# First attention: where the pieces of projections and transposes stand around the scores

### What does this kernel compute?

```python
B, L, D = x.shape                                  # 4, 512, 512
proj = x @ W_qkv
q, k, v = jnp.split(proj, (NQ * HD, (NQ + NKV) * HD), axis=-1)   # 32 query heads, 8 key heads, HD = 64
q = _apply_rope(q.reshape(B, L, NKV, QM, HD), cos, sin)
k = _apply_rope(k.reshape(B, L, NKV, HD), cos, sin)
attn = jnp.einsum('bqhmd,bkhd->bhmqk', q, k) * sm_scale
attn = jnp.where(mask, -jnp.inf, attn)             # masks the nearest 128 positions
w = jax.nn.softmax(jnp.concatenate([attn, sink], axis=-1), axis=-1)[..., :-1]
out = jnp.einsum('bhmqk,bkhd->bqhmd', w, v).reshape(B, L, NQ * HD)
x = _layernorm(x + out @ W_out)
```

### What does the change do?

The projection of keys and values is cut into four pieces of three products (steps 1 and 2, before and behind the scores) where it had four, four and four. That of the first query pair is cut into three of four (steps 4 and 5) where it had two of six. The transposes that spread the denominators move ahead of the scores of step 3, the transposes of v behind them; the first tile of the output projection moves behind the scores of step 5. On the other engines the instructions that go with these pieces move along: copies out of `M`, shuffles, rotations, the split of v and the normalising.

```diff
--- before.py
+++ after.py
@@ -361,29 +361,25 @@
                     pe.wait_ge(rope_in, NBLOCK * u + 3)
                     if b == B - 1:
                         pe.wait_ge(raw_lo, 3 * g + 3)
-                    project("kv", b + 1, 0, 4)
+                    project("kv", b + 1, 0, 3)
                 if st == 2 and this:
-                    project("kv", b + 1, 8, 12)
-                if st == 3 and this:
-                    pe.wait_ge(rope_in, NBLOCK * u + 4)
-                    stand(s, pe)
-                    transpose_v()
+                    project("kv", b + 1, 6, 9)
+                if st == 3 and before:
+                    if this:
+                        pe.wait_ge(rope_in, NBLOCK * u + 4)
+                    else:
+                        pe.wait_ge(o_norm, 2 * u - 1)
+                    pe.wait_ge(spread_done, 2 * u)
+                    transpose_spread()
                 if st == 4 and this:
-                    if before:
-                        pe.wait_ge(o_norm, 2 * u)
-                    else:
-                        pe.wait_ge(v_done, u + 2)
-                    project("q0", b + 1, 0, 6)
-                if st in (5, 6, 7) and before:
-                    if st == 5:
-                        if this:
-                            pe.wait_ge(rope_in, NBLOCK * u + 5)
-                        if b == 1:
-                            pe.wait_ge(raw_lo, 3 * g + 2)
-                        pe.wait_ge(o_lo, 2 * u)
-                    elif this:
+                    pe.wait_ge(v_done, u + 2)
+                    project("q0", b + 1, 0, 4)
+                if st == 5 and this:
+                    project("q0", b + 1, 8, 12)
+                if st in (6, 7) and before:
+                    if this:
                         pe.wait_ge(x_added, QT * (u - 1) + (1 if st == 6 else 3))
-                    t = {5: 0, 6: 1, 7: 3}[st]
+                    t = {6: 1, 7: 3}[st]
                     project_out(t, s.M[:] if this else s.S[:, t, :])
 
             def late_turn(g, b, st, before, this):
@@ -391,16 +387,25 @@
                 if st == 0 and this:
                     project("q1", b, 6, 12)
                 if st == 1 and this:
-                    project("kv", b + 1, 4, 8)
-                if st == 3 and before:
+                    project("kv", b + 1, 3, 6)
+                if st == 2 and this:
+                    project("kv", b + 1, 9, 12)
+                if st == 3 and this:
+                    if before:
+                        pe.wait_ge(o_norm, 2 * u)
+                    else:
+                        pe.wait_ge(rope_in, NBLOCK * u + 4)
+                    stand(s, pe)
+                    transpose_v()
+                if st == 4 and this:
+                    project("q0", b + 1, 4, 8)
+                if st == 5 and before:
                     if this:
-                        pe.wait_ge(v_done, u + 2)
-                    else:
-                        pe.wait_ge(o_norm, 2 * u - 1)
-                    pe.wait_ge(spread_done, 2 * u)
-                    transpose_spread()
-                if st == 4 and this:
-                    project("q0", b + 1, 6, 12)
+                        pe.wait_ge(rope_in, NBLOCK * u + 5)
+                    if b == 1:
+                        pe.wait_ge(raw_lo, 3 * g + 2)
+                    pe.wait_ge(o_lo, 2 * u)
+                    project_out(0, s.M[:] if this else s.S[:, 0, :])
                 if st == 6 and before:
                     if this:
                         pe.wait_ge(x_added, QT * (u - 1) + 2)
@@ -575,22 +580,22 @@
                     if st == 2 and this and b == B - 1:
                         weight_rest(3 * g + 4, raw_w[:, :, W_REST], wq[0][:, :, W_REST], wq[1][:, :, W_REST])
                     if st == 3 and this:
-                        rotate(NBLOCK * u + 3, half)
                         candidate(u, 3)
                         put_candidate(b, 3)
-                        rope_rest(NBLOCK * u + 3, half)
+                        rotate(NBLOCK * u + 3, half)
                     if st == 4:
                         if before:
                             o_rest(2 * u - 1, 1)
                         if this:
                             candidate(u, 4)
                             put_candidate(b, 4)
+                            rope_rest(NBLOCK * u + 3, half)
                     if st == 5 and this:
                         denominators(2 * u, 0)
-                        rotate(NBLOCK * u + 4, full)
                         candidate(u, 5)
                         put_candidate(b, 5)
                         spread_out(2 * u)
+                        rotate(NBLOCK * u + 4, full)
                     if st == 6 and this:
                         rope_rest(NBLOCK * u + 4, full)
                         candidate(u, 6)
@@ -704,21 +709,21 @@
                             nc.scalar.copy(pT[0][:, i, :], s.T[:, i, :]).then_inc(t_hi, 1)
                     if st == 0 and before:
                         o_split(2 * u - 2, 0)
-                    if st == 2 and this:
-                        rope_evacuate(NBLOCK * u + 3, None)
                     if st == 4 and before:
                         o_split(2 * u - 1, 1)
+                    if st == 5 and this:
+                        rope_evacuate(NBLOCK * u + 4, u + 2)
                     if this if st >= 1 else before:
                         exponentials(g, b, st, before)
                     if not this:
                         continue
                     if st == 0:
                         rope_evacuate(NBLOCK * u + 2, None)
-                    if st == 4:
-                        rope_evacuate(NBLOCK * u + 4, u + 2)
                     if st == 1:
                         rope_split(NBLOCK * u + 2, full)
-                    if st == 3:
+                    if st == 2:
+                        rope_evacuate(NBLOCK * u + 3, None)
+                    if st == 4:
                         rope_split(NBLOCK * u + 3, half)
                     if st == 6:
                         rope_split(NBLOCK * u + 4, full)
@@ -826,10 +831,10 @@
                             dve.wait_ge(t_hi, 2 * (STEPS * u + st - 3) + 1 + i)
                             nc.vector.tensor_tensor(pT[1][:, i, :], s.T[:, i, :], pT[0][:, i, :].bitcast(F32),
                                                     ALU.subtract).then_inc(t_lo, 1)
-                    if st == 3 and this:
-                        v_split(u + 1, (b + 1) % 2)
-                    if st in (5, 6, 7) and before:
-                        t = {5: 0, 6: 1, 7: 3}[st]
+                    if st == 3 and before:
+                        normalise(2 * u - 1)
+                    if st in (6, 7) and before:
+                        t = {6: 1, 7: 3}[st]
                         add_output(u - 1, b - 1, t, s.M[:] if this else s.S[:, t, :])
                     if this:
                         maximum(g, b, st)
@@ -843,8 +848,11 @@
                         reciprocals(2 * u - 1)
                     if st == 5 and this:
                         reciprocals(2 * u)
-                    if st == 3 and before:
-                        normalise(2 * u - 1)
+                    if st == 3 and this:
+                        rope_swap(NBLOCK * u + 3, half)
+                        v_split(u + 1, (b + 1) % 2)
+                    if st == 5 and before:
+                        add_output(u - 1, b - 1, 0, s.M[:] if this else s.S[:, 0, :])
                     if st == 6 and before:
                         add_output(u - 1, b - 1, 2, s.M[:] if this else s.S[:, 2, :])
                     if st == 7 and this:
@@ -860,15 +868,14 @@
                     if st == 1:
                         take_bit(1)
                     if st == 2:
-                        rope_swap(NBLOCK * u + 3, half)
                         select(u, 1)
                     if st == 3:
                         take_bit(2)
                     if st == 4:
-                        rope_swap(NBLOCK * u + 4, full)
                         select(u, 2)
                         take_bit(3)
                     if st == 5:
+                        rope_swap(NBLOCK * u + 4, full)
                         select(u, 3)
                     if st == 6:
                         select(u, 4)
```

### Where does the old version spend its time?

One profiled execution on the slowest core, in us unless ns is written; L12 is line 12 of the kernel. 1 busy time (PEld: TensorE's weight loads), 2 busy tenths in 40 slices (PEclk: granted clock), 3 DMA queues, 4 the chain that ended last, 5 costly groups with the idle time before them and its releaser, 6 DMA issues. The chain is left out here.

```text
span 2820.6 us, 38376 instructions
## 1 busy us (share of the span) xinstructions
PE 2494.2 (88%) x12364; PEld 1931.1 (68%) x12364; DVE 2018.4 (72%) x3277; ACT 1561.8 (55%) x3725; POOL 1237.0 (44%) x1100
## 2 busy tenths in 40 slices
PE   4899998999989999999985899996599999799997
PEld 3677776777767767677664666774477877588886
DVE  2788888888888888888884777766477767344544
ACT  2676777776777677676763332321476666342331
POOL 2766766666666566766663300000011211245443
PEclk9999999999999999999998999998699999899999
DMA  3212222122221221222212211112223322110000
GB/s 108 60 50 57 61 53 60 50 57 61 53 61 50 57 61 46 68 50 57 60 46 98 83 45 45 47 42 107 75 68 69 74 60 46 51 40 16 15 0 30
DMA packets 106868, 157.71 MB, mean 56 GB/s; under 512 B 14784, under 2 KB 52160, under 8 KB 105792
## 3 DMA queue, kind: packets, MB, share of 16 engines
q1 hardware_dynamic: 106688, 155.47, 20.5%
HBM read 59.86 MB, written 19.01 MB: 28 GB/s over the span
## 5 line engine op out<-in xcount | busy, mean ns | idle before, releaser
L827 DVE TENSOR_TENSOR b_pT_lo<-T,b_pT_hi 128x512 fp32r<-128x512 f32 x512 | 328.7, 682 | 85.3 <-ACT b_pT_hi L704 83.3
L780 DVE TENSOR_REDUCE b_mx<-S 128x2 f32<-128x1024 f32 x256 | 311.8, 1218 | 78.2 <-PE S L436 78.1
L673 ACT ACTIVATE b_probs<-S,b_nm 128x512 f32<-128x512 f32 x512 | 351.2, 700 | 0.0
L450 PE MATMUL T<-ident,b_probs 128*128 128x128 f32 x2048 | 273.2, 277 | 18.0 <-ACT b_probs L673 17.8
L704 ACT CAST b_pT_hi<-T 128x512 fp32r<-128x512 f32 x512 | 274.6, 587 | 21.3 <-PE T L450 15.8
L450 PEld LDWEIGHTS T<-ident,b_probs 128*128 128x128 f32 x2048 | 242.6, 143 | 63.8 <-ACT b_probs L673 32.5
L467 PE MATMUL O<-b_pT_hi,b_v 128*128 128x512 f32 x512 | 221.5, 433 | 27.2 <-DVE b_pT_lo L827 27.1
L502 POOL TENSOR_TENSOR b_rope_x<-b_rope_x,b_cos 128x512 f32<-128x512 f32 (+1 forms) x98 | 161.8, 1651 | 170.1 <-DVE b_rope_s L808 169.9
L1596 POOL TENSOR_TENSOR e_lo<-e_m,e_hi 128x512 fp32r<-128x512 f32 x32 | 41.2, 1286 | 385.4 <-ACT e_hi L1638 385.4
L467 PE MATMUL O<-b_pT_lo,b_v 128*128 128x512 f32 x512 | 205.6, 402 | 0.0
L436 PE MATMUL S<-b_kl,b_qs 128*128 128x512 f32 x512 | 182.4, 437 | 0.0
(11 more groups left out here) (254 smaller groups left out, 7205.2 us busy)
## 6 DMA issues: line engine op xcount, KB each, us to landing
b_qs<-b_rope_h SPq DMA_DIRECT2D x130, 128.0 KB, 2.3
b_qs<-b_rope_l SPq DMA_DIRECT2D x130, 128.0 KB, 2.3
d_q_raw<-in_w_ternary SPq DMA_DIRECT2D x96, 128.0 KB, 2.1
b_idx<-in_idx SPq DMA_DIRECT2D x33, 260.0 KB, 2.7
b_kh<-b_rope_h SPq DMA_DIRECT2D x66, 128.0 KB, 2.3
b_kl<-b_rope_l SPq DMA_DIRECT2D x66, 128.0 KB, 2.3
w<-b_wsel SPq DMA_DIRECT2D x32, 260.0 KB, 2.0
e_kh<-e_hi SPq DMA_DIRECT2D x64, 128.0 KB, 2.4
```

The source lines that it names most:

```text
L450: last = nc.tensor.transpose(s.T[:, i, P * t:P * (t + 1)], probs[:, head % 2, t, P * kt:P * (kt + 1)], s.ident[:])
L673: last = nc.scalar.activation(probs[:, h % 2, t, :], s.S[:, 2 * ((st - 1) % 2) + i, :], ACT.Exp, bias=nm[:, h % 2, t:t + 1], scale=SCALE, ...
L780: nc.vector.reduce_max(mx[:, st % 2, :], s.S[:, 2 * (st % 2):2 * (st % 2) + 2, :], AX.X).then_inc(mx_done, 1)
L827: nc.vector.tensor_tensor(pT[1][:, i, :], s.T[:, i, :], pT[0][:, i, :].bitcast(F32), ALU.subtract).then_inc(t_lo, 1)
```

### How fast was the old version?

| what | value |
|---|---|
| time, median of 3 runs | 2827.17 us (2822.68 to 2831.16) |
| profiled execution, own time | 2822.36 us |
| its span | 2820.6 us |
| TensorE products busy | 2494.2 us, 88% of the span |
| VectorE busy | 2018.4 us, 72% |
| ScalarE busy | 1561.8 us, 55% |
| GpSimd busy | 1237.0 us, 44% |
| mean granted TensorE clock | 0.966 |

### What was expected?

TensorE was taken to set the first attention's pace, so its waits were summed: about 1.5 us less and 1.1 us more, 0.4 us a unit, times 32 is 13 us, giving 2814 us, range 2784 to 2838.

### Did it help?

About level: a run takes 0.29% less time than it did.

The kernel after takes 2815.09 us (median of 20 runs, 2806.42 to 2819.62); the kernel before, run beside it, takes 2823.25 us (20 runs, 2812.64 to 2833.88). The ratio is 0.9971, with a 95% interval of 0.9960 to 0.9982: faster by 0.29%, about 8 us. The profiled execution of after took 2815.86 us and has a span of 2814.1 us, 6.5 us less than that of before.

What follows compares the result with a forecast made beforehand.

Steps and rivals of the forecast that it cites:

- within 0.3%: Whole kernel: the outcome class of a time within 0.3% of the kernel before, given a chance of 0.24.
- faster by over 0.3%: Whole kernel: the outcome class of a gain above 0.3%, given a chance of 0.52.
- The main cause that was given for it: First attention: TensorE sets the pace and its products only change places, so shorter TensorE waits bring the gain, 13 us.
- the sum, 0.4 us a unit times 32: First attention, 32 units: about 1.5 us less and 1.1 us more waiting a unit, in all 13 us gained.
- Step 2, the copy of the projection moved behind the exponentials: First attention: the next transposes find their probabilities ready, saving about 0.46 us a unit.
- Step 3, only 0.2 us gained: First attention: TensorE's longest wait, 1.7 us a unit, becomes one for the normalising; only some 0.2 us is gained.
- Step 4, a new wait of 0.5 us for the split of v: First attention: the query projection waits for the values' split, now behind the maximum and a shuffle, by estimate 0.5 us.
- Step 5, a new wait of 0.5 to 0.9 us because of GpSimd's later rotation: First attention: key rotation some 5 us later holds up query pair copy and output projection, by estimate 0.5 to 0.9 us.
- Steps 5 and 6, the waits for the low halves and for the sum into x partly covered: First attention: both waits, about 0.67 us each a unit, partly covered by an output projection behind the scores.
- The way to the other side: First attention, late steps: GpSimd's later rotation holds ScalarE 1.5 us rather than 0.7; the kernel ends near 2840 us.

### Why the prediction came true in its time, and where it was wrong

The time was forecast at 2814 us and measured at 2815.09 us. The forecast gain was 13 us from a start of 2827.17 us; the measured one is 8 us from 2823.25 us. At 0.29% it falls just within the class "within 0.3%", which had been given 0.24, and not in "faster by over 0.3%" with 0.52. The main cause that was given for it is wrong, and the cause that the runs show was not in it.

**What caused the outcome.** The kernel after is faster mainly because the falls of TensorE's clock cost it less. Through the first attention TensorE's clock falls to half (1.2 GHz) again and again, behind the gap in which TensorE waits in step 3. In the profiled execution of the kernel before this happened 10 times and in that of the kernel after 22 times, and yet it costs less after. With the clock held up by unused products in the gap, the kernel before alone came down to 2808.67 us and the kernel after to 2806.78 us (in two sets of runs), and 29 units of the attention took 1263.00 and 1262.07 us: at full clock the change is worth about 1 us. Without those products the 29 units take 1277.16 us before and 1271.84 us after, so the falls of the clock cost 14.2 and 9.8 us, and of the 5.3 us by which the kernels differ there 4.4 us are the clock's.

Where they cost less is seen in the traces. The stretches in 14 units of batches 0, 2 and 3 cost 0.4 us a unit, since TensorE, late from the slow stretch, no longer finds the wait for the copy of the query pair in step 5 (the step takes 5.24 to 5.38 us in place of 6.5 to 6.6). That makes them cheap; still they add, as in the kernel before only two such units lost 1.6 us each. What shrinks is the loss in batch 1, where seven units of either kernel have a stretch: 2.2 us a unit before, of which up to 0.4 us is a longer gap and not the clock, and 1.1 us after. There step 5 keeps its wait in six of the seven units. In batch 1 of the kernel after the gap lies ahead of the scores of step 3 and no longer behind them, and a wait of 0.41 us for the normalising, which the one unit at full clock has behind those scores, is gone or at most 0.21 us in the seven; why the stretch costs so much less there was not tested.

**The step that failed: the sum, 0.4 us a unit times 32, on the premise that TensorE sets the pace.** At full clock the gain is 0.02 us a unit (43.49 to 43.47). The sum took each of TensorE's waits as time won or lost, but they are not independent: at full clock, in batches 0 and 2, its waits add up to 2.96 us a unit before and 3.21 us after, in units of the same length. With the piece of the table lookup moved behind the subtraction of the rotated keys on GpSimd, the wait of 1.0 us in step 5 went away and steps 5 to 7 together took 17.4 us where they had taken 17.5; and with that subtraction put ahead of the one for the output, which then ended 2.2 us later, units at full clock became 1.1 us longer, though TensorE's work was the same. This points to VectorE, GpSimd and ScalarE as what sets the unit at full clock. Which loop of theirs closes from unit to unit was not settled by these runs.

**The granted clock was left out.** The prediction did not speak of it. It held the time by luck: 13 us were to come from waits. In its place about 6 us less were lost in units with a half-clock stretch (18.9 to 13.0 us in units 1 to 30, up to 2.8 us of it in longer gaps), the rest of the gain came at the ends of the attention, and the start lay 4 us below that of the forecast.

**Step 2, the copy of the projection moved behind the exponentials:** right for the wait. TensorE's wait for the probabilities went from 17.8 to 2.7 us over the attention.

**Step 3, only 0.2 us gained:** wrong for the wait, which grew from 1.19 to 1.91 us in batches 0 and 2. TensorE comes there earlier by what step 2 gains, but what it waits for ends hardly earlier, so that steps 1 to 3 together gain 0.2 us (14.94 to 14.74 us in batch 0) where 0.46 us for step 2 and 0.2 us for step 3 had been added up. That this longer gap would lower the clock in twice as many units was missed, and so was batch 1, where the spread transposes now wait up to 2.6 us for GpSimd (20.1 us in 8 units); a long wait for the split of v, up to 3.0 us, had stood there before.

**Step 4, a new wait of 0.5 us for the split of v:** wrong; that wait is 2.2 us in all, in four units.

**Step 5, a new wait of 0.5 to 0.9 us because of GpSimd's later rotation:** nearly right at full clock, 1.0 us. The rotation starts 5.0 us later, as forecast, and takes 4.15 us where about 4.5 us had been reckoned. The wait is missing in the units of batches 0, 2 and 3 with a half-clock stretch, and this is what makes those cheap.

**Steps 5 and 6, the waits for the low halves and for the sum into x partly covered:** more than that for these two (27.1 to 9.4 us, 21.0 us to none over the attention), but a wait for the sum into x of 0.3 to 0.5 us came up in step 7 (11.9 us), which had not been looked for.

**The way to the other side,** GpSimd's rotation holding ScalarE 1.5 us rather than 0.7: it held TensorE 1.0 us in step 5, and the outcome was not that. With the subtraction for the output moved later, which is the same mechanism made stronger, the kernel took 2863.88 us.

### What carries over to other kernels?

An engine that is busy 90% of the time need not set the pace: where removed waits come back at the next step at the same sum, look for the loop on the other engines. Compare units at the same granted clock before waits are added up, and the same units batch by batch before a gain is given a place; the clock can be held for this with unused products in the gap. Here the gaps of 1.6 to 3.0 us in TensorE's stream cost time through the clock behind them, and filling them with unused products made the kernel before 0.5% faster. When an instruction is moved in one engine's queue, as the subtraction that made the kernel after 1.8% slower, look for everything that stands behind it in the queues of those who wait for it.

### What did the runs show of the hardware?

TensorE's clock fell to half, 1.2 GHz, in or just behind gaps of 1.6 to 3.0 us in a stream whose other waits were about 1.0 us at most. In units 1 to 30 of the kernel before no stretch followed the 15 gaps of 1.2 us; two followed the seven of 1.6 us, and seven the eight of 2.4 to 3.0 us. In the kernel after eight followed the 15 gaps of 1.9 us, and 13 the 15 of 2.1 to 2.6 us. Six to eight unused products in the gap, 1.4 to 1.8 us of work, took the units with a stretch from 9 to none in one kernel and from 21 to one in the other.

The predicated copy of 128x520 elements on VectorE took 0.73 us in a unit of the kernel before, where it began 0.18 us ahead of GpSimd's rotary product; 1.80 us in the kernel after, where it began 0.10 us behind GpSimd's subtraction for the output; and 3.06 us with the lookup piece moved back, where it began 0.08 us behind that subtraction and GpSimd's next instructions followed at once. The copy and GpSimd's instruction beside it, in this order:

```profile
748.40 0.73 DVE L775 COPY_PREDICATED b_two<-b_bit,b_odd 128x520 f32<-128x520 uint16 x1
748.58 1.66 POOL L502 TENSOR_TENSOR b_rope_x<-b_rope_x,b_cos 128x512 f32<-128x512 f32 x1 [1.98 <-DVE b_rope_s L808]
```

```profile
697.64 1.80 DVE L780 COPY_PREDICATED b_two<-b_bit,b_odd 128x520 f32<-128x520 uint16 x1
697.54 1.28 POOL L536 TENSOR_TENSOR b_o_lo<-b_o,b_o_hi 128x512 fp32r<-128x512 f32 x1
```

```profile
692.56 3.06 DVE L780 COPY_PREDICATED b_two<-b_bit,b_odd 128x520 f32<-128x520 uint16 x1
692.48 1.28 POOL L536 TENSOR_TENSOR b_o_lo<-b_o,b_o_hi 128x512 fp32r<-128x512 f32 x1
```

GpSimd's lookup piece that began while the copy ran took 1.49 us, in place of 0.77 in most other places. The page "SBUF — State Buffer" of the Trainium skill (Who interferes with whom) says that a VectorE instruction with two inputs from SBUF contends with a GpSimd instruction that reads SBUF; the trace agrees with it in these lines, where the copy took longer when it was the second to begin, but no run here tried the copy by itself.
